# Cross attention of a decoder layer: the third tile's sine product is added by TensorE, with weight rows loaded in exchanged halves

### What is the reference?

```python
q_hk = (hidden_q @ Wq.T).reshape(B, S, H, K)                  # S 256, H 16 heads, K 128
q_big = jnp.einsum('bshk,hkq->bshq', q_hk, w_kc_q)            # q 384
q_big = q_big * cos_q + rotate_half(q_big) * sin_q            # rotate_half: [-x[192:], x[:192]]
q_r = jnp.einsum('bshq,hqr->bhsr', q_big, W_qr)               # r 64
scores = jnp.einsum('bhsr,bhlr->bhsl', q_r, k_r)
attn = softmax(scores)
ctx_c = jnp.einsum('bhsl,bld->bhsd', attn, kv_r)
...
return ctx @ Wo.T
```

### What does the change do?

The third tile's sine product is written by one VectorE instruction of 128 partitions, in place, with its halves not exchanged. GpSimd no longer adds the third tile. C contracts four operands instead of three: the two rotated tiles, the third tile's cosine product, and its sine product, the last against a fourth block of weights that holds W_qr's rows of the third tile with the two halves of 64 rows exchanged. That block is loaded from the same array by two more DMA transfers for each group of four heads. C waits for VectorE's third rope instead of GpSimd's second addition. The tile xq is now kept in the space of rot2.

```diff
-        wkq, wqr = e.wkq, two("wqr", [P, HG, 3, R])
+        wkq, wqr = e.wkq, two("wqr", [P, HG, 4, R])
...
-        xq = sb("xq", [P, NT, D], F16)
+        xq = rot2.rearrange("p j h t -> p (j h t)")[:, 0:NT * D // 2].bitcast(F16).rearrange("p (t d) -> p t d", t=NT)
...
         def load_r(sp, g):
-            sp.dma_start(wqr[g % 2], a["W_qr"][g]).then_inc(l_wr2[g % 2], 16)
+            rows, swapped = a["W_qr"][g], wqr[g % 2][:, :, 3, :]
+            sp.dma_start(wqr[g % 2][:, :, 0:3, :], rows).then_inc(l_wr2[g % 2], 16)
+            sp.dma_start(swapped[0:HR], rows[HR:P, :, 2, :]).then_inc(l_wr2[g % 2], 16)
+            sp.dma_start(swapped[HR:P], rows[0:HR, :, 2, :]).then_inc(l_wr2[g % 2], 16)
...
-        ROPED = (2, 4, 7)
+        ROPED = (2, 4, 6)
...
                 def C(u):
...
-                    for j in range(3):
-                        pe.wait_ge(g_rope, 2 * u + (1, 1, 2)[j])
+                    for j, turned in enumerate((rot[:, 0], rot[:, 1], rot[:, 2], rot2[:, 2])):
+                        if j == 0:
+                            pe.wait_ge(g_rope, u + 1)
+                        if j == 2:
+                            pe.wait_ge(d_B, 6 * u + ROPED[2])
                         for h in range(2):
                             ins = pe.matmul(bC[h * R:(h + 1) * R, 0:T], wqr[g % 2][:, 2 * u % HG + h, j, :],
-                                            rot[:, j, h, :], start=(j == 0), stop=(j == 2), skip_group_check=True)
+                                            turned[:, h, :], start=(j == 0), stop=(j == 3), skip_group_check=True)
...
-                    dve.tensor_tensor(rot[:, j], src, over(cosq, whole), ALU.mult).then_inc(d_B, 1)
-                    for rows, partners in ((whole, whole),) if j < 2 else ((low, high), (high, low)):
-                        dve.tensor_tensor(rot2[partners, (1, 0, 2)[j]], src[rows], over(sinq, rows), ALU.mult).then_inc(d_B, 1)
+                    dve.tensor_tensor(rot[:, j], src, over(cosq), ALU.mult).then_inc(d_B, 1)
+                    dve.tensor_tensor(rot2[:, (1, 0, 2)[j]], src, over(sinq), ALU.mult).then_inc(d_B, 1)
...
-                    if j:
-                        pool.wait_ge(d_B, 7 * u + ROPED[j])
-                        tiles = slice(0, 2) if j == 1 else slice(2, 3)
-                        pool.tensor_tensor(rot[:, tiles], rot[:, tiles], rot2[:, tiles], ALU.add).then_inc(g_rope, 1)
+                    if j == 1:
+                        pool.wait_ge(d_B, 6 * u + ROPED[j])
+                        pool.tensor_tensor(rot[:, 0:2], rot[:, 0:2], rot2[:, 0:2], ALU.add).then_inc(g_rope, 1)
```

More of the change, by code:

```diff
@@ L1375, in Bq @@
                     if n >= 2:
-                        pe.wait_ge(d_B, 7 * ((n - 2) // 3) + ROPED[(n - 2) % 3])
+                        pe.wait_ge(d_B, 6 * ((n - 2) // 3) + ROPED[(n - 2) % 3])
                     for h in range(2):
@@ L1385, in C @@
                     if u % 2 == 0:
-                        pe.wait_ge(l_wr2[g % 2], BEFORE[2 + g % 2] + g // 2 * 16 + 16)
+                        pe.wait_ge(l_wr2[g % 2], BEFORE[2 + g % 2] + g // 2 * 48 + 48)
                     if u >= 1:
                         pe.wait_ge(a_C, u)
-                    for j in range(3):
-                        pe.wait_ge(g_rope, 2 * u + (1, 1, 2)[j])
+                    for j, turned in enumerate((rot[:, 0], rot[:, 1], rot[:, 2], rot2[:, 2])):
[3 more added lines that the diff above has]
+                            pe.wait_ge(d_B, 6 * u + ROPED[2])
                         for h in range(2):
                             ins = pe.matmul(bC[h * R:(h + 1) * R, 0:T], wqr[g % 2][:, 2 * u % HG + h, j, :],
-                                            rot[:, j, h, :], start=(j == 0), stop=(j == 2), skip_group_check=True)
+                                            turned[:, h, :], start=(j == 0), stop=(j == 3), skip_group_check=True)
                     ins.then_inc(q_C, 1)
@@ L1546, in rope @@
                     src = bB[n % 2].rearrange("p (h t) -> p h t", h=2)
-                    over = lambda table, rows: table[rows, j, :].unsqueeze(1).broadcast_to([rows.stop - rows.start, 2, T])
-                    whole, low, high = slice(0, P), slice(0, HR), slice(HR, P)
+                    over = lambda table: table[:, j, :].unsqueeze(1).broadcast_to([P, 2, T])
                     if n == 0:
                         dve.wait_ge(l_c, 32)
-                    dve.tensor_tensor(rot[:, j], src, over(cosq, whole), ALU.mult).then_inc(d_B, 1)
-                    for rows, partners in ((whole, whole),) if j < 2 else ((low, high), (high, low)):
-                        dve.tensor_tensor(rot2[partners, (1, 0, 2)[j]], src[rows], over(sinq, rows), ALU.mult).then_inc(d_B, 1)
+                    dve.tensor_tensor(rot[:, j], src, over(cosq), ALU.mult).then_inc(d_B, 1)
+                    dve.tensor_tensor(rot2[:, (1, 0, 2)[j]], src, over(sinq), ALU.mult).then_inc(d_B, 1)
                 def Ds(u):
```

### What does the profiler show before the change?

The page is one execution under the profiler, slowest core; times in us unless marked ns, Lnnn a source line. Parts: engine busy times, 40 slices in busy tenths (PEclk is TensorE's granted clock), DMA queues, the critical chain, the costliest instruction groups (busy, mean ns, idle before and its releaser), DMA issues. The chain is left out here.

```text
span 452.1 us, 7990 instructions; the slowest of 8 cores (446.4 to 452.1 us)
## 1 busy us (share of the span) xinstructions
PE 387.7 (86%) x3027; PEld 313.6 (69%) x3027; DVE 249.1 (55%) x468; ACT 239.9 (53%) x500; POOL 259.8 (57%) x224
## 2 busy tenths in 40 slices
PE   3687888988899898997869989595999999889994
PEld 3586876987669886695545774475888888665782
DVE  1553785277853778536344234563765556736544
ACT  3657445945349343493313242447787766645760
POOL 1557696659947589665490055076686875522432
PEclk9889997999999899998888999998999999999998
DMA  7994121100008200370000521599879646000001
GB/s 178 324 286 164 41 102 36 59 2 1 1 0 264 100 1 1 112 238 1 1 2 1 157 76 46 128 288 287 274 153 278 207 161 217 14 0 2 0 2 46
DMA packets 11702, 48.08 MB, mean 106 GB/s; under 512 B 1296, under 2 KB 1808, under 8 KB 9872
## 3 DMA queue, kind: packets, MB, share of 16 engines
q1 hardware_dynamic: 11664, 47.57, 34.9%
HBM read 47.04 MB, written 0.52 MB: 105 GB/s over the span
## 5 line engine op out<-in xcount | busy, mean ns | idle before, releaser
L585 PE MATMUL bank<-xh,w_high 128*128 128x256 f32 x192 | 64.1, 334 | 4.9 <-POOL w_low L1138 2.2
L1138 POOL TENSOR_TENSOR w_low<-wp,w_high 128x512 fp32r<-128x512 f32 x32 | 40.7, 1278 | 42.3 <-ACT w_high L863 42.3
L585 PE MATMUL bank<-xl,w_high 128*128 128x256 f32 x192 | 55.9, 291 | 0.0
L585 PE MATMUL bank<-xh,w_low 128*128 128x256 f32 x192 | 55.6, 289 | 0.0
L1638 POOL TENSOR_TENSOR rot<-rot 128x1024 f32<-128x1024 f32 (+1 forms) x16 | 29.4, 1846 | 34.8 <-DVE rot L1553 34.8
L585 PEld LDWEIGHTS bank<-xh,w_high 128*128 128x128 f32 x192 | 38.6, 201 | 7.9 <-issue 4.2
L585 PEld LDWEIGHTS bank<-xl,w_high 128*128 128x128 f32 x192 | 38.9, 203 | 1.2 <-issue 1.2
L585 PEld LDWEIGHTS bank<-xh,w_low 128*128 128x128 f32 x192 | 38.4, 200 | 0.0
L798 PE MATMUL bank<-wo,at 128*128 128x512 f32 x64 | 34.6, 644 | 1.0 <-DVE at L1102 1.0
L1138 POOL TENSOR_TENSOR w_low<-wz,w_high 128x512 fp32r<-128x512 f32 x16 | 21.0, 1311 | 11.3 <-ACT w_high L863 11.3
L1174 POOL TENSOR_TENSOR mneg<-m,pack 128x512 f16<-128x512 f32 x24 | 27.3, 1163 | 0.0
(11 more groups left out here) (261 smaller groups left out, 1180.4 us busy)
## 6 DMA issues: line engine op xcount, KB each, us to landing
wp<-in_W_qkv SPq DMA_DIRECT2D x8, 512.0 KB, 11.8
wp<-in_W_qkv SPq DMA_DIRECT2D x4, 1024.0 KB, 12.9
wz<-in_W_z SPq DMA_DIRECT2D x4, 1024.0 KB, 9.6
wo<-in_W_out SPq DMA_DIRECT2D x4, 1024.0 KB, 9.1
wkq<-in_w_kc_q SPq DMA_DIRECT2D x4, 768.0 KB, 10.7
wkv<-in_WgT SPq DMA_DIRECT2D x6, 512.0 KB, 6.9
wp<-in_WqT SPq DMA_DIRECT2D x6, 512.0 KB, 8.3
wkv<-in_WuT SPq DMA_DIRECT2D x5, 512.0 KB, 10.0
```

Source lines behind the costliest of these rows:

```text
L585: ins = pe.matmul(bank, w[:, k, :], x[:, k, :], start=(k == 0 and part == 0), stop=(k == DC - 1 and part == 2))
L1138: pool.tensor_tensor(wl[n % RING], raw_tile(n), wh[n % RING].bitcast(F32), ALU.subtract).then_inc(g_wl, 1)
```

### How long did it take before?

| what | before |
|---|---|
| median of 3 runs | 453.93 us (452.39 to 455.06) |
| profiled execution, its own time | 453.92 us |
| its span on the slowest core (core 7) | 452.1 us; the cores 446.4 to 452.1 |
| TensorE matmul busy | 387.7 us (86%), 3027 records |
| VectorE, ScalarE, GpSimd busy | 249.1, 239.9, 259.8 us |
| mean granted TensorE clock, core 7 | 0.955 |
| L1393 (C), PE MATMUL | 96 records, 379 ns median, first start 300.0, last 396.5 us |
| L1553 (sine products), VectorE | 32 instructions, 682 ns median, 16 of them of 64 partitions |
| L1638 (additions), GpSimd | 16 instructions, 1849 ns median: 8 of 1024 and 8 of 512 elements |
| load of W_qr, each of four | 384 KB in one transfer, 7.5 us median from issue to landing |

### What did the forecast say?

The prediction took TensorE to bound the pair loop where the change acts. Added matmuls 3.9, less 1.0 for earlier scaling, plus 0.7 for loads gave +3.6 us, from 453.9 to 457.5 us, range 455.3 to 460.5.

### Faster or slower?

The kernel now needs 0.69% more time.

| what | before | after |
|---|---|---|
| median | 453.83 us (15 runs) | 456.22 us (15 runs) |
| ratio of the two | | 1.0069, 95% interval 1.0050 to 1.0087 |
| span of the slowest core, profiled execution | 452.1 us (core 7) | 456.3 us (core 1) |
| that execution's own time | 453.92 us | 458.06 us |

What follows compares the result with a forecast made beforehand.

Steps and rivals of the forecast that it cites:

- That TensorE bounds the loop: Pair loop, 326 to 352 us: TensorE is busy 13.00 of every 13.00 us, so nothing hides added matmuls.
- The price of one added matmul: Contraction with W_qr: 0.24 us a matmul, two more a pair, 0.48 us a pair, 3.9 us over eight pairs.
- The step back on VectorE: Scaling behind the third tile's rope: one 64-row product less, about 0.7 us a pair; 1.0 us taken off TensorE's waits.
- GpSimd's second addition: Third tile's addition on GpSimd, 8 instructions, goes away; no matmul waits for it, so no gain was counted.
- The loads: Each W_qr load grows from 384 to 512 KB, 256-byte pieces; 128 KB is 0.5 us, two early loads together 0.7 us.
- That terms add up: Whole kernel: matmuls 3.9, less 1.0 for TensorE's waits, plus 0.7 for loads, summed to +3.6 us.
- The strongest way to the other side: Pair loop: 64-column matmuls overlap, about 2 us added, earlier scaling returns 1.6 us, ending near 454.3 us; no separate chance given.

### Why was the prediction right, and which of its sizes were off?

The main cause of the measured +3.1 us is TensorE's own time for the 16 added float32 matmuls, in a loop where TensorE has no gap. With two more matmuls a pair and nothing else the kernel before became 3.6 us slower (ratio 1.0080), and with the change but without its loads 3.4 us slower. With the change but without the two matmuls, the average span of the cores at an undisturbed clock was level with the kernel before (448.7 us beside 449.1 us, and 449.0 beside 448.6 in a second run). From the first record of C, the contraction with W_qr, to the next matmul the trace of after shows 1.88 us, before 1.45 us, and the distance between two pairs' C rose by the same amount, from 13.21 to 13.64 us.

- That TensorE bounds the loop, so that added matmuls cost their whole time: right. The whole increment of C came back in every distance between pairs from the second to the seventh. In the first, where TensorE waits for the softmax, it cannot be read; averaged over all cores the two matmuls alone cost 2.8 us (2.3 to 3.3), a little less than eight times 0.43.
- The price of one added matmul, 0.24 us (six hold TensorE for 1.45 us), 3.9 us in all: the mechanism was right, the size was off. Two more cost 0.43 us, 3.4 us over eight pairs. The division by six spread over the matmuls what is paid once a group: 1.45 us are three pairs of matmuls at 0.43 us, 1.29 in all, and 0.16 for the group.
- The step back on VectorE, whose one instruction less lets the softmax's scaling start earlier, was put at 1.0 us on account of three waits of 1.6 us in all: the sum was right, the place was narrower. With the shorter rope alone (no added matmuls, no added loads) the slowest core's time fell by 0.7 us, which is not clear of zero (-1.7 to +0.3), and the span averaged over all cores by 1.2 us, which is (-1.7 to -0.7). It is one wait, in the last full slot, where no matmuls of a later pair stand ahead of the transposes: 1.18 us before, 0.21 us with the shorter rope alone, and the last distance fell from 11.65 to 10.69 us on every core. VectorE saved more than the 0.7 us forecast for it. Its order before and after, core 7 each, first before:

```profile
388.93 0.68 DVE L1551 TENSOR_TENSOR rot<-bank,cosq 128x512 f32<-128x512 f32 x1
389.64 1.41 DVE L1553 TENSOR_TENSOR rot<-bank,sinq 64x512 f32<-64x512 f32 x2
391.08 0.17 DVE L1566 RECIPROCAL rsm<-sm 128x2 f32<-128x2 f32 x1
```

```profile
389.38 0.68 DVE L1556 TENSOR_TENSOR rot<-bank,cosq 128x512 f32<-128x512 f32 x1
389.98 0.68 DVE L1557 TENSOR_TENSOR rot<-bank,sinq 128x512 f32<-128x512 f32 x1
390.58 0.15 DVE L1570 RECIPROCAL rsm<-sm 128x2 f32<-128x2 f32 x1
```

From the cosine product's start to the reciprocal's it was 2.15 us and is 1.20 us, 0.95 less. The prediction counted only the length of one instruction.

- That GpSimd's second addition was on no path to the end: right. Its busy time fell by 10 us (259.8 to 249.6), and the middle distances with the shorter rope alone did not move.
- The loads, 0.7 us for 256 KB at 263 GB/s: too small as a price by itself. The changed loads alone cost 1.5 us (0.5 to 2.5), and 1.5 us (0.9 to 2.2) averaged over all cores. The sizing went by bytes, and it took only the new block to be in small pieces; the packets grew by 3712 for 0.52 MB, and the old part of W_qr now comes in pieces of 768 bytes where it came in pieces of 3072. Whether it is the packets that cost the time is not shown. In the window from 280 to 400 us the queue's packets took on average over the cores 66.7% of 16 engines before and 71.1% with the changed loads alone, 5 us more of the 120, where 0.52 MB at the rate of before would be 1.8 us. But with untouched loads the same share was 65.2%, 65.8% and 68.8% in three other kernels, and single cores of them read from 61.2 to 73.0%, so no more than the direction can be taken from it. On core 1 the difference was larger than on average, from

```profile
q1 hardware_dynamic: 6192, 22.55, 65.4%
```

to, with the changed loads alone,

```profile
q1 hardware_dynamic: 9904, 23.07, 75.7%
```

The Trainium skill, "DMA: Bandwidth & Descriptors", section "Specifications", says that a transfer must have at least 512 bytes to run at line rate; the runs here agree in direction, since the exchanged block comes in pieces of 256 bytes, but no run varied the size of the pieces alone.

- That terms add up: not refuted. By the slowest core's time the parts measured alone are 3.6 for the matmuls, 1.5 for the loads and -0.7 for the rope, 4.4 us, and the whole change measured 3.1 (2.3 to 3.9); each part is uncertain by about 1 us, so the two agree. Averaged over all cores the parts are 2.8, 1.5 and -1.2, 3.1 us. There is a sign in single executions that the loads cost less inside the change: the second distance exceeded the undisturbed one by 1.08 us on average with the loads alone, by 0.36 us in the change, and by 0.24 us on the ten undisturbed cores of the change without its two matmuls. A reason would be that the loads' loss comes through the softmax's chain (sign work waits for a load, then exponentials, then scaling, then the transposes on TensorE), whose scaling step the change starts 0.95 us earlier. That was not tested by itself.
- The strongest way to the other side, that the two heads' matmuls of 64 columns overlap, so that about 2 us are added: the overlap is there, the saving is not. In the kernel before, two records of C, one of each head, start within 0.03 us, and the next two 0.22 us later. The 1.45 us from which the price was taken contained this overlap already, so nothing further came off: one more such pair of matmuls cost 0.43 us.

That the forecast of +3.6 us came near the measured +3.1 is partly luck in the sizes: the matmuls were put 0.5 us too high (3.9 against 3.4) and the loads 0.8 us too low (0.7 against 1.5 alone).

What stays open is how much of the +3.1 us the loads make within the change. The change without them measured 3.4 us (2.2 to 4.7), so the time gives nothing for them; in the profiled execution of the change they may have hit cores 0 and 1 (14.56 and 15.58 us in the second distance, 13.60 or 13.61 on the others), and core 1 was the one that ended last. A core can lose time there without them too: with the shorter rope alone one core read 14.13 us where the others read 13.2 to 13.4.

### What carries over to other kernels?

Work that is moved from idle engines onto the engine that bounds the stage costs its full time, however small it looks beside what the others save: 10 us of GpSimd's work and 6 us of VectorE's were saved for 3.4 us more on TensorE, and 1.0 us came back, at the one place where TensorE waited. Before such a trade, read from the trace how often the bounding engine waits for what is being shortened. And measure an added instruction by the distance between starts with and without it, not by dividing a group's length: that shows what is paid once a group, and matmuls that run side by side come as one. For a load look at the number and size of its packets as well as its bytes, the old ones too when their place in SBUF is cut up. And compare all cores before a difference of one core is read: a queue's busy share moved from 61 to 73% between cores with the loads untouched.

### What did the runs show of the hardware that was not expected?

- Two VectorE instructions of 64 partitions that exchange halves delayed what follows by 0.95 us more than one instruction of 128 partitions, although one such instruction lasts 0.68 us. Half the partitions saves nothing of the length (678 to 693 ns in both forms), and beside the 0.60 us by which one such instruction follows another when both have 128 partitions, 0.35 us more went into the gaps.
- Three transfers in the place of one for W_qr went with longer waits of ScalarE on loads between 286 and 345 us, 7.9 us on average over the cores against 4.8 (4.5 to 8.7 on core 1), with only 2% more bytes from 280 to 400 us (22.55 to 23.07 MB). Three kernels with the loads of before read 2.6, 3.1 and 4.5 us on average, the changed kernel 5.7.
- Two float32 matmuls with weights of 64 columns, one to each half of the partitions that are written, ran side by side: their records start in twos within 0.03 us, 0.22 us from one two to the next, and matmuls of 128 columns leave single records 0.22 us apart.
